# Softmax of a contextual attention stage: normalise the exponentials in place and transpose them, in place of a product with a diagonal

### Which function is being tuned?

```python
Xd = X[:, :, ::2, ::2]                       # 32 x 32 positions, L = 1024
scores = einsum('bpcuv,blcuv->blp', Xp, Wn)  # 3 x 3 patches against normalised patches
yi = softmax(scores * mm * 10, axis=1) * mm  # over the 1024 patches
T = einsum('blij,blcuv->bcijuv', yi, deconv_W)
canvas = canvas.at[...].add(T)               # overlapping 4 x 4 patches are added
...                                          # then self attention and experts
```

### What was edited?

The diagonal buffers go away. `finish` multiplies the 128 x 1024 exponentials by the reciprocal of their sum in place, and `transpose_exps` waits for that and turns the eight blocks with plain transposes against the identity.

```diff
                     chain(nc.vector.reciprocal(rz[:, pt:pt + 1], zs[:, pt:pt + 1]))
-                    if pt >= 2:
-                        dve.wait_ge(sem("exps_turned"), pt - 1)
-                    nc.vector.tensor_scalar(diag[pt % 2][:], ident[:], rz[:, pt:pt + 1], None, ALU.mult).then_inc(sem("diag_ready"), 1)
+                    nc.vector.tensor_scalar(e[pt % 2][:], e[pt % 2][:], rz[:, pt:pt + 1], None, ALU.mult).then_inc(sem("exps_normed"), 1)
...
                 def transpose_exps(pt):
-                    pe.wait_ge(sem("exp_done"), pt + 1)
-                    pe.wait_ge(sem("diag_ready"), pt + 1)
+                    pe.wait_ge(sem("exps_normed"), pt + 1)
                     if pt >= 2:
                         pe.wait_ge(sem("turned_out"), pt - 1)
                     for lt in range(LT):
                         k = 4 + 2 * (pt % 2) + lt // 4
-                        last = nc.tensor.matmul(ps[:, k, (lt % 4) * P:(lt % 4 + 1) * P], e[pt % 2][:, lt * P:(lt + 1) * P], diag[pt % 2][:], start=True, stop=True)
+                        last = nc.tensor.transpose(ps[:, k, (lt % 4) * P:(lt % 4 + 1) * P], e[pt % 2][:, lt * P:(lt + 1) * P], ident[:])
                     last.then_inc(sem("exps_turned"), 1)
```

More of the change, by code:

```diff
@@ L108, in build @@
                   "key_ready", "key_high", "key_split", "value_ready", "value_out", "turned_sel", "kept_sel",
-                  "pooled_done", "pooled_kept", "columns_folded", "diag_ready", "exps_turned", "gram_kept",
+                  "pooled_done", "pooled_kept", "columns_folded", "exps_turned", "exps_normed", "gram_kept",
                   "mask_ready", "mask_turned", "mask_kept", "moved_on", "parity_ready", "pasted", "rows_folded", "scores_ready", "scores_scaled",
@@ L653, in contextual_attention @@
         rz = sbt("rz0", [P, LT])
-        diag = [sbt(f"diag{i}", [P, P]) for i in range(2)]
         stage = [sbt(f"stage{i}", [P, ROWS, LT, PAD]) for i in range(2)]
```

### Where does the old version spend its time?

One profiled execution on the slowest core, in us unless ns is written; L12 is line 12 of the kernel. 1 busy time (PEld: TensorE's weight loads), 2 busy tenths in 40 slices (PEclk: granted clock), 3 DMA queues, 4 the chain that ended last, 5 costly groups with the idle time before them and its releaser, 6 DMA issues. The chain is left out here.

```text
span 3458.4 us, 61046 instructions
## 1 busy us (share of the span) xinstructions
PE 3079.4 (89%) x25919; PEld 1415.9 (41%) x25919; DVE 2646.2 (77%) x2609; ACT 2450.7 (71%) x3030; POOL 206.1 (6%) x291
## 2 busy tenths in 40 slices
PE   4889999996978999998778999999598999999678
PEld 3744333333744333333664333333484433333254
DVE  4657899898456999988574899899665788999823
ACT  3319999995416999996533999998541899999520
POOL 1000000000000000000000000000000000000000
PEclk9999999997998999999799999999698899999879
DMA  0003454452001444544000444454100244444389
GB/s 28 1 1 74 102 113 103 100 110 73 2 0 37 102 102 106 111 96 109 14 1 1 98 105 102 102 109 97 62 1 1 61 102 102 105 102 105 86 286 361
DMA packets 61424, 291.56 MB, mean 84 GB/s; under 512 B 14976, under 2 KB 15392, under 8 KB 34000
## 3 DMA queue, kind: packets, MB, share of 16 engines
q0 software_dynamic: 32000, 218.12, 27.9%
q1 hardware_dynamic: 27984, 60.97, 5.2%
q10 hardware_dynamic: 1152, 8.39, 0.6%
HBM read 64.69 MB, written 21.43 MB: 25 GB/s over the span
## 5 line engine op out<-in xcount | busy, mean ns | idle before, releaser
L1290 DVE TENSOR_TENSOR S<-S,ring 128x2048 f32<-128x2048 f32 x768 | 1760.2, 2292 | 143.9 <-ACT ring L1270 75.2
L1270 ACT ACTIVATE ring<-ps 128x1536 f32<-128x1536 f32 x1024 | 1486.2, 1451 | 0.0
L1187 PE MATMUL ps<-ring,V 128*32 128x512 f32 x8192 | 1083.5, 606 | 1.1 <-ACT ring L1270 1.1
L1264 ACT ACTIVATE ring<-ps 128x512 f32<-128x512 f32 x1024 | 614.5, 600 | 55.5 <-PE ps L1176 32.6
L1176 PEld LDWEIGHTS ps<-qhi,khi 32*128 32x128 f32 x4096 | 197.1, 182 | 913.3 <-ACT ring L1264 851.3
L1176 PE MATMUL ps<-qhi,khi 32*128 32x512 f32 x4096 | 521.6, 498 | 49.8 <-ACT ring L1264 42.1
L1176 PE MATMUL ps<-qlo,khi 32*128 32x512 f32 x4096 | 416.8, 394 | 0.0
L1176 PE MATMUL ps<-qhi,klo 32*128 32x512 f32 x4096 | 415.0, 394 | 0.0
L1187 PEld LDWEIGHTS ps<-ring,V 128*32 128x32 f32 x8192 | 167.7, 108 | 393.8 <-issue 365.2
L853 PE MATMUL ps<-C,XT 128*128 128x512 f32 x512 | 220.8, 593 | 5.8 <-DVE C L768 5.8
L1161 POOL DMA_DIRECT2D M<-ring x160 | 135.1, 844 | 1464.1 <-ACT ring L1270 1428.4
(11 more groups left out here) (252 smaller groups left out, 2520.9 us busy)
## 6 DMA issues: line engine op xcount, KB each, us to landing
M<-ring POOLq DMA_DIRECT2D x192, 1024.0 KB, 7.0
W<-in_L_ffn_weight_dram POOLq DMA_DIRECT2D x16, 1024.0 KB, 10.4
W<-in_L_ffn_weight_dram SPq DMA_DIRECT2D x16, 1024.0 KB, 15.2
X<-in_x_dram SPq DMA_DIRECT2D x20, 512.0 KB, 5.1
t_scratch<-X SPq DMA_DIRECT2D x4, 2048.0 KB, 6.3
inverse_over_qlo<-zi_scratch SPq DMA_DIRECT2D x112, 64.0 KB, 2.0
tin<-t_scratch SPq DMA_DIRECT2D x3, 2048.0 KB, 12.3
out_dram<-tin ACTq DMA_DIRECT2D x6, 1024.0 KB, 6.0
```

Of the source, the lines that this page charges most:

```text
L1187: last = nc.tensor.matmul(ps[h * D:(h + 1) * D, 7, :], V[:, kt, h * D:(h + 1) * D], PR[:, t % PBUFS, h * BANK:(h + 1) * BANK], start=(kt = ...
L1264: nc.scalar.activation(PR[:, t % PBUFS, 0:BANK], ps[:, 0, :], ACT.Exp, scale=SCALE1).then_inc(sem("exp_done"), 1)
L1270: nc.scalar.activation(PR[:, t % PBUFS, BANK:H * BANK], ps[:, s:s + 3, :].rearrange("p a n -> p (a n)"), ACT.Exp, scale=SCALE1).then_inc(s ...
L1290: nc.vector.tensor_tensor(dst, dst, PR[:, t % PBUFS, :], ALU.add).then_inc(sem("tile_added"), 1)
```

### What were the times without the change?

| what | value |
|---|---|
| time, median of 3 runs | 3457.76 us |
| time of the profiled execution | 3460.29 us |
| span in its profile | 3458.4 us |
| TensorE matmul busy | 3079.4 us (89%) |
| VectorE busy | 2646.2 us (77%) |
| ScalarE busy | 2450.7 us (71%) |
| mean granted TensorE clock | 0.943 of full speed |
| products with the diagonal (L814) | 512 records, 70.1 us busy, 32.9 us idle before them |
| scores (L795), with 128 x 256 and other widths | 864 records, 187.5 us busy in the page's row |

### Did it help?

The kernel now needs 0.51% less time.

The changed kernel takes 3441.29 us (median of 5 runs, 3436.74 to 3442.68) against 3457.76 us before (median of 5 runs, 3451.18 to 3465.68): a ratio of 0.9949 with a 95% interval of 0.9931 to 0.9967, so about 0.5% faster. The profiled execution took 3442.68 us, and its span is 3441.0 us (before 3458.4).

A forecast was written before the change was run, and what follows sets the result against it. TensorE was taken to bound each image's first five tiles, VectorE nearly the last three. Savings of 1.7, 1.2, nothing and 1.3 us made some 4.1 per image, 16 for four: 3441.5 us, between 3433 and 3452.

The forecast's parts named there:

- TensorE's saving per tile: Turning a tile's eight blocks on TensorE: transposes take some 0.87 us where products delayed the next scores 1.71, saving 0.85 us.
- The pass: VectorE's scaling of 1024 columns replaces making the diagonal, 0.29 us: taken as 0.75 us, so 0.45 us more per tile.
- The first two intervals: First two gaps between turns in each image, bound by TensorE: 1.7 us saved.
- The next two: Third and fourth gaps between turns, path through ScalarE into VectorE's folds: both shorter turns count, about 1.2 us saved.
- The three after them: From the sixth tile on, VectorE is the limit: 0.43 us of waiting goes, about what VectorE's scaling adds, so nothing.
- The last interval: After the eighth turn, nothing hides it: VectorE waits 3.51 us; about 1.3 us saved per image.
- The halving of the turn at the low clock: Last turn of each image, at half the clock after 5.42 us of idle time: its 3.75 us are halved.
- less the longer pass: At the last turn, VectorE's added scaling time is subtracted from the halved turn's saving, leaving about 1.3 us.
- The strongest way to a slower kernel: TensorE's clock falls two tiles earlier, scores double, some 4.4 us each: about 19 us lost, near 3477; held unlikely, slower 0.03.

### Why was the prediction right?

The prediction was 3441.5 us, with a range of 3433 to 3452; the kernel takes 3441.29. The main cause is that TensorE turns a block of exponentials with one record instead of two. With the transposes alone in the kernel before (its waits kept, the diagonal still made, the division by the sum left out) it took 3432.76 us against 3460.44. With all the rest of the change but products with the identity in place of the transposes it took 3464.89 us. So the transposes bring the gain, and the longer pass of VectorE costs a part of it: from the first turn to the pasting an image takes 75.09 us before, 68.27 with the transposes alone and 70.37 with the whole change.

Below, a turn is the transposition of one tile's eight blocks, and an interval runs from the start of one turn to the start of the next; the figures are of the second image unless said otherwise. The rearranged waits bring nothing that can be seen: the first three intervals follow the kind of turn alone, 11.4, 11.4 and 8.2 us with transposes, 12.3, 12.3 and 9.1 with products, whichever waits go with them.

Term by term, for one image:

- TensorE's saving per tile was put at 0.85 us; it is 0.92, since eight transposes hold the scores back by 0.79 us and not 0.87. The estimate is about eight times the 0.11 us that each further transpose had taken; measured it is 0.10 for each of the eight.
- The pass, VectorE's product of 128 x 1024 exponentials with the reciprocal, was put at 0.75 us; it takes 754 ns, 0.47 us more than the diagonal's 287.
- The first two intervals, bound by TensorE, were to save 1.7 us and saved 1.84. The next two, in which the path goes over into VectorE's folds, were to save 1.2 us and saved 0.92 and 0.50.
- The three after them, where VectorE was held to be the limit, were to change by nothing, since its wait of 0.43 us for the turned blocks would go and about as much be added by the longer pass. That is what two of them show (-0.03 and -0.02 us): the wait is gone. The one between them grew by 0.37 us, so that together they lost 0.32: the sixth turn now follows 2.29 us of idle time and runs at a granted clock of 0.50, 1.97 us, where the seventh takes 1.09 at the full clock.
- The last interval, from the eighth turn to the first pasting product, was to save 1.3 us and saved 1.78. The halving of the turn at the low clock was right (3.75 to 1.97 us). The step that failed is "less the longer pass": that pass runs before the turn starts and was already in the interval ahead, so it was taken off twice.
- Left out altogether was the pasting, the products that come after the last fold: its first eight take 0.63 us longer (7.28 to 7.91 us, up to the start of the next group), and 0.47 us on average over the four images. In both kernels they begin at a granted clock of 0.50, and on average over that stretch it fell from 0.70 to 0.64.

The prediction's terms add up to 4.2 us per image, which it gave as some 4.1, and the measured sum is 4.1 (75.09 and 7.28 us against 70.37 and 7.91). The mechanism was right, but that the time agrees to 0.2 us is luck: the intervals saved 0.5 us more than the terms say, and the pasting, not foreseen, took 0.6 us back. The table of granted clocks by stretch in the second image shows the second. Columns: stretch, us, busy TensorE, weight load, VectorE, ScalarE, GpSimd, each with its instructions, granted clock, DMA share and GB/s. The kernel before:

```profile
907.38:982.47 75.09, 59.24 (x371) 53.19 (x370) 54.23 (x84) 28.65 (x85) 0.09 (x1) 0.92 0.00 1
982.47:989.75 7.28, 5.83 (x8) 2.18 (x8) 4.93 (x5) 3.13 (x3) 1.80 (x2) 0.70 0.00 0
```

The changed kernel:

```profile
903.72:974.09 70.37, 52.62 (x308) 46.13 (x306) 57.37 (x84) 28.95 (x85) 0.09 (x1) 0.87 0.00 1
974.09:982.00 7.91, 6.46 (x9) 2.49 (x9) 4.93 (x5) 3.13 (x3) 1.80 (x2) 0.64 0.00 1
```

In the turns' stretch TensorE has 6.6 us less to do and the granted clock falls from 0.92 to 0.87; VectorE has 3.1 us more. That the pasting takes longer because TensorE has less to do is not shown, and other runs speak against it: with the transposes alone, where TensorE has as little to do, its first products took 7.15 us, and with products in place of the transposes 7.89. Why the clock rises later there stays open.

The strongest way to a slower kernel was, by the prediction, that the clock falls two tiles earlier and the remaining scores take double, which would lose 19 us in all. Its condition came true in part and its price did not. The clock did fall at the sixth turn, but the scores behind it were slow in their first nine records only, 2.06 us against 1.40, and the next nine took 1.32 us again; the seventh turn ran at the full clock. These scores were done 3.7 us before VectorE took them up (955.81 and 959.50), so what was lost is the 0.37 us above.

The Trainium skill (VectorE: DVE Perf Modes, The perf-mode tier table) gives a float32 `tensor_scalar` in SBUF twice the rate of a `tensor_tensor`, 1227 ns for 2048 columns. By that the pass over 1024 columns would run at the doubled rate too; the trace agrees in the direction, with a factor of 1.6 that decides here: 754 ns where a `tensor_tensor` of the same size takes 1.23 us. The Trainium skill (TensorE: Matmul & The Clock Gate, Terms) calls the transpose mode four times faster for float32. Here a turn of eight blocks holds TensorE for 0.79 us as transposes and 1.71 us as products, a factor of 2.2, and the measurement decides.

### What carries over to other kernels?

A float32 product with a diagonal both turns and scales, but it takes TensorE two records where a transpose takes one; if the vector engine has room for the scaling, moving it there is worth the difference only in the stretches that TensorE sets, so price each stretch by what ends its wait last. When a dependency chain runs through several engines, charge each piece once, in the interval in which it runs. A stage that the change does not touch can move by as much as a term of the sum: here the first pasting products took 0.63 us longer in an image where 4.7 us were gained ahead of them. Before such a shift is put down to the change, look at the same stage in every image and in runs that vary the change by halves.

### What did the runs show of the hardware?

The last turn's length is the clock. After 5.42 us of idle time it took 3.75 us as products, after 6.33 us 1.97 as transposes; with 22 products that nothing reads put into that gap it took 2.02 and 1.09. The granted clock of these turns, in the second image, is the lower of its two levels (0.50, that is 1.2 GHz) without the added products and the higher (1.00, 2.4 GHz) with them:

| turn | idle before it, us | its length, us | granted clock |
|---|---|---|---|
| eighth, kernel before | 5.42 | 3.75 | 0.50 |
| eighth, kernel before, with the added products | 0.58 | 2.02 | 1.00 |
| eighth, changed kernel | 6.33 | 1.97 | 0.50 |
| eighth, changed kernel, with the added products | 1.47 | 1.09 | 1.00 |
| sixth, changed kernel | 2.29 | 1.97 | 0.50 |
| sixth, transposes alone in the kernel before | 1.85 | 1.06 | 1.00 |

The Trainium skill (TensorE: Matmul & The Clock Gate, Part 4: PE-mode transpose) says that the full clock does not engage for the transpose mode, which does not count as busy in the same way. The sixth turn of the changed kernel, at the low clock after transposes and 2.29 us of idle time, fits that, but the same transposes with 1.85 us of idle time ran at full clock (1.06 us).

What lowers the clock at the sixth turn stays open. The changed kernel's took 1.97, 1.97, 1.81 and 1.97 us in the four images. In the run of it with the added products, which come only after the seventh turn, the sixth took 1.09 us in the first image after the same idle time and 1.97 in the others:

```profile
138.94 1.09 PE L810 MATMUL ps<-ident,e 128*128 128x128 f32 x8 [2.29 <-DVE e L722]
```

So neither the idle time nor the transposes alone decide it.

A stage that was not touched moves in steps. The self attention takes 571.5 to 571.7 us in all four images of the kernel before; in the run with the transposes alone it takes 568.0 us in the first two images and 571.6 and 571.5 in the others; with the added products in the changed kernel 567.8, 569.3, 568.0 and 567.9. The difference lies near its start, in what clock TensorE is granted while the attention's first products begin. The stretches from 20 to 60 us after the stage's start, second image, in the columns above, the kernel before:

```profile
1067.00:1077.00 10.00, 10.00 (x40) 5.45 (x39) 9.96 (x26) 8.65 (x15) 0.00 (x0) 1.00 0.00 0
1077.00:1087.00 10.00, 10.00 (x72) 8.33 (x70) 3.72 (x5) 7.35 (x12) 0.00 (x0) 1.00 0.00 0
1087.00:1097.00 10.00, 6.67 (x46) 2.83 (x45) 0.00 (x0) 7.22 (x8) 0.56 (x1) 0.61 0.06 21
1097.00:1107.00 10.00, 10.00 (x100) 3.66 (x100) 8.12 (x4) 8.26 (x10) 0.00 (x0) 0.88 0.23 87
```

The kernel before with the transposes alone:

```profile
1047.60:1057.60 10.00, 10.00 (x40) 5.46 (x39) 10.00 (x26) 8.65 (x15) 0.00 (x0) 1.00 0.00 0
1057.60:1067.60 10.00, 10.00 (x72) 8.33 (x70) 3.72 (x5) 7.34 (x12) 0.00 (x0) 1.00 0.01 2
1067.60:1077.60 10.00, 6.27 (x70) 2.69 (x73) 0.95 (x1) 8.47 (x10) 0.56 (x1) 1.00 0.16 58
1077.60:1087.60 10.00, 10.00 (x112) 3.47 (x104) 9.57 (x5) 9.96 (x11) 0.84 (x1) 1.00 0.32 88
```

From 20 to 40 us the two do the same work at the full clock, and both then idle 1.9 us; after it the one is granted 0.61 and 0.88, the other 1.00, and the first has 146 records done where the second has 182. These steps of up to 4 us per image, 12 us over the four in the changed kernel with the added products, are as large as the effect under study, which is why the conclusions above rest on the intervals between turns. What decides the step is open: the same kernel shows both in its own images. For the changed kernel it matters little: its profiled execution has 571.8 to 571.9 us in three images and 569.35 in one, 1.4 us less in all than the kernel before.
